# Tail weight halves in slots 12 to 17, and output bias additions on VectorE

## The edit

The six high halves go one to a slot into slots 12 to 17 on ScalarE, ahead of the slot's eighth exponential. The six low halves go into the same slots on VectorE, as the slot's last instruction. The four additions of the output bias row leave GpSimd for VectorE: two at the end of slot 30, two behind it. The amount of computation is the same.

```diff
--- before.py
+++ after.py
@@ -113,7 +113,7 @@
 
 
     PREP_AT = HEADS - 3
-    HIGH_AT = {(HEADS - 3, 1): 0, (HEADS - 3, 2): 1, (HEADS - 2, 0): 2, (HEADS - 2, 1): 3, (HEADS - 2, 2): 4}
+    HIGH_AT = {12: 0, 13: 1, 14: 2, 15: 3, 16: 4, 17: 5}
     GH = 4
     GROUPS = H // GH
     VUNITS = B * H
@@ -1276,11 +1276,11 @@
 
             def act_slot(u):
 
-                def tail_weights(part):
-                    if (u, part) == (HEADS - 3, 0):
+                def tail_weights():
+                    if u == HEADS - 3:
                         nc.scalar.mul(bo_diag[:, :], ident[:, :], bo_all[:, 0:1]).then_inc(tail_made, 1)
-                    if (u, part) in HIGH_AT:
-                        tail_high(HIGH_AT[u, part])
+                    if u in HIGH_AT:
+                        tail_high(HIGH_AT[u])
 
                 def project(half):
                     if projects(u):
@@ -1289,7 +1289,8 @@
                 project(0)
                 exponentials(u, 0)
                 exponentials(u, 1)
-                tail_weights(0)
+                if u == HEADS - 3:
+                    tail_weights()
                 exponentials(u, 2)
                 project(1)
                 exponentials(u, 3)
@@ -1298,18 +1299,17 @@
                     value_high(unit_in(u))
                 elif u == 0:
                     chunk_high(2)
-                tail_weights(1)
                 exponentials(u, 5)
                 exponentials(u, 6)
                 if u == 0:
                     chunk_high(3)
-                tail_weights(2)
+                if u in HIGH_AT:
+                    tail_weights()
                 exponentials(u, 7)
                 exponentials(u, 8)
 
             for u in range(HEADS - 1):
                 act_slot(u)
-            tail_high(5)
 
             def block_high(c, blk):
 
@@ -1559,6 +1559,14 @@
                 nc.vector.tensor_tensor(o_sb[:, par, js[0]:js[-1] + 1, c0:c0 + DH], src[:, :, 0:DH],
                                         o_den[:, g, :].unsqueeze(2).to_broadcast([P, n, DH]), ALU.mult).then_inc(o_ready, 1)
 
+            def add_output_row(c):
+
+                if c == 0:
+                    dve.wait_ge(row_made, 2)
+                tiles = slice(CT * c, CT * (c + 1))
+                nc.vector.tensor_tensor(x_sb[:, tiles, :], x_sb[:, tiles, :], bo_row[:, :].unsqueeze(1).to_broadcast([P, CT, E]), ALU.add)\
+                    .then_inc(bo_added, 1)
+
             def tail_norm():
 
                 dve.wait_ge(prep_full, 2)
@@ -1637,6 +1645,11 @@
                     bias_row()
                 outputs(1)
                 tail_weights(2)
+                if u in HIGH_AT:
+                    tail_low(HIGH_AT[u])
+                if u == HEADS - 2:
+                    add_output_row(0)
+                    add_output_row(1)
 
             nc.vector.memset(minus_half[:, :], -0.5).then_inc(half_ready, 1)
             nc.vector.memset(minus_halves[:, :], -0.5).then_inc(half_ready, 1)
@@ -1738,8 +1751,8 @@
 
             for u in range(HEADS - 1):
                 dve_slot(u)
-            for n in range(6):
-                tail_low(n)
+            add_output_row(2)
+            add_output_row(3)
 
             def block_low(c, blk):
 
@@ -2079,14 +2092,6 @@
                 nc.gpsimd.tensor_tensor(p_hl[:, u % 2, 1, cols], p32[:, ring_at(u, r), :], p_hl[:, u % 2, 0, cols], ALU.subtract)\
                     .then_inc(plo_done, 1)
 
-            def add_output_row(c):
-
-                if c == 0:
-                    pool.wait_ge(row_made, 2)
-                tiles = slice(CT * c, CT * (c + 1))
-                nc.gpsimd.tensor_tensor(x_sb[:, tiles, :], x_sb[:, tiles, :], bo_row[:, :].unsqueeze(1).to_broadcast([P, CT, E]), ALU.add)\
-                    .then_inc(bo_added, 1)
-
             def add_forward_row(y):
 
                 if y == 0:
@@ -2184,20 +2189,16 @@
             low(HEADS - 1, 2)
             low(HEADS - 1, 3)
             low(HEADS - 1, 4)
-            add_output_row(0)
             low(HEADS - 1, 5)
             low(HEADS - 1, 6)
             low(HEADS - 1, 7)
             low(HEADS - 1, 8)
-            add_output_row(1)
             steps_begin()
             steps_made(0)
             late_rstd(ln_of[1, 0])
             steps_made(1)
-            add_output_row(2)
             rows_zeroed()
             late_rstd(ln_of[1, 1])
-            add_output_row(3)
             steps_sloped(0)
             hidden_low(0, 0)
             add_forward_row(0)
```

## The program it belongs to

```python
x = x + attn_a(layernorm(x), Wq, Wk, Wv, bq, bk, bv, Wo, bo)    # causal, 16 heads of 64
x = x + ffn(layernorm(x), w1, b1, w2, b2)                       # width 512, relu
x = x + attn_b(layernorm(x), W_qk, W_v, alibi_slope)            # causal, one head of 128, ALiBi
x = x + ffn(layernorm(x), w1, b1, w2, b2)

def attn_a(x, ...):
    q, k, v = (einsum("bse,hed->bhsd", x, W) + b for W, b in ...)
    p = softmax(where(causal, q @ k.T / sqrt(64), -inf))
    return concat_heads(p @ v) @ Wo + bo
```

## Baseline

| | us |
|---|---|
| median of 3 runs | 563.49 |
| lowest, highest | 560.9, 563.72 |
| span of the profiled execution | 561.3 |
| TensorE matmul busy | 526.3 (94%) |
| VectorE busy | 446.3 (80%) |
| ScalarE busy | 469.0 (84%) |
| GpSimd busy | 453.8 (81%) |
| TensorE's share of the chain that ended last | 75% |

### Its profile

One profiled execution on the slowest core, in us unless ns is written; L12 is line 12 of the kernel. 1 busy time (PEld: TensorE's weight loads), 2 busy tenths in 40 slices (PEclk: granted clock), 3 DMA queues, 4 the chain that ended last, 5 costly groups with the idle time before them and its releaser, 6 DMA issues.

```text
span 561.3 us, 17932 instructions
## 1 busy us (share of the span) xinstructions
PE 526.3 (94%) x6864; PEld 371.1 (66%) x6864; DVE 446.3 (80%) x1382; ACT 469.0 (84%) x925; POOL 453.8 (81%) x447
## 2 busy tenths in 40 slices
PE   4888999999999999999999999998989998798897
PEld 3654666666666666766667666675679695656576
DVE  5878888888888888888888888887785575788943
ACT  3888998999988999989999899998973978573995
POOL 5678989888888888888888888888983977654885
PEclk9979999999999999999999999999999999998999
DMA  9442343332433324333243332435147100000002
GB/s 227 109 113 57 72 110 86 96 96 68 114 87 97 95 64 118 87 95 96 60 122 80 102 97 58 124 78 198 40 151 272 68 3 2 1 1 2 1 21 57
DMA packets 35461, 48.03 MB, mean 86 GB/s; under 512 B 10777, under 2 KB 16817, under 8 KB 35377
## 3 DMA queue, kind: packets, MB, share of 16 engines
q1 hardware_dynamic: 33264, 46.35, 30.2%
q10 hardware_dynamic: 2112, 0.54, 0.4%
HBM read 12.27 MB, written 9.44 MB: 39 GB/s over the span
## 4 chain that ended last, share of the span: by engine, by line
PE 75%; DVE 8%; issue 6%; ACT 5%; POOL 5%; DMA 1%; DVEq 0%; POOLq 0%; ACTq 0%
PE psum L562 11%; PE psum L620 10%; PE psum L621 10%; PE psum L516 7%; PE psum L518 6%; PE psum L517 6%; PE psum L600 6%; PE psum L602 6%; PE psum L601 6%; PE psum L623 2%; POOL h_lo L2146 1%; PE psum L781 1%; POOL rstd L2024 1%; ACT xn L1164 1%; DVE st_lo L1515 1%
## 5 line engine op out<-in xcount | busy, mean ns | idle before, releaser
L2079 POOL TENSOR_TENSOR p_hl<-p,p_hl 128x512 f16<-128x512 f32 x288 | 328.5, 1165 | 48.4 <-ACT p_hl L1264 44.6
L1532 DVE CUSTOM_DVE_ANT_0 max_junk<-psum,mask_s 128x1024 bf16<-128x1024 f32 (+7 forms) x256 | 190.4, 753 | 32.7 <-issue 32.6
L1263 ACT ACTIVATE p<-psum 128x512 f32<-128x512 f32 x288 | 175.9, 611 | 13.8 <-PE psum L623 12.2
L1264 ACT ACTIVATE p_hl<-psum 128x512 f16<-128x512 f32 x288 | 177.2, 615 | 0.0
L620 PE MATMUL psum<-q_hl,k_hh 128*128 128x512 f16 (+3 forms) x384 | 125.6, 327 | 0.5 <-ACT p_hl L1264 0.4
L600 PE MATMUL psum<-v_all,p_hl 128*128 128x65 f16 x1152 | 124.8, 193 | 1.1 <-POOL p_hl L2079 1.0
L601 PE MATMUL psum<-v_all,p_hl 128*128 128x64 f16 x1152 | 124.9, 192 | 0.0
L602 PE MATMUL psum<-v_all,p_hl 128*128 128x65 f16 x1152 | 124.4, 194 | 0.0
L621 PE MATMUL psum<-q_hm,k_l 128*128 128x512 f16 (+3 forms) x384 | 122.3, 327 | 0.0
L600 PEld LDWEIGHTS psum<-v_all,p_hl 128*128 128x128 f16 x1152 | 107.1, 98 | 16.1 <-POOL p_hl L2079 1.2
L601 PEld LDWEIGHTS psum<-v_all,p_hl 128*128 128x128 f16 x1152 | 106.2, 97 | 4.8
(11 more groups left out here) (206 smaller groups left out, 1109.1 us busy)
## 6 DMA issues: line engine op xcount, KB each, us to landing
k_hh<-st_hi SPq DMA_DIRECT2D x64, 128.0 KB, 2.3
o_scratch<-o_sb SPq DMA_DIRECT2D x16, 512.0 KB, 2.6
o_in<-o_scratch SPq DMA_DIRECT2D x8, 1024.0 KB, 8.6
q_hl<-st_hi SPq DMA_DIRECT2D x32, 128.0 KB, 2.4
q_hl<-st_lo SPq DMA_DIRECT2D x32, 128.0 KB, 2.4
k_l<-st_lo SPq DMA_DIRECT2D x32, 128.0 KB, 2.3
q_hm<-st_hi SPq DMA_DIRECT2D x32, 128.0 KB, 2.4
x_sb<-in_L_attn_a_x SPq DMA_DIRECT2D x4, 256.0 KB, 3.9
```

What stands on the lines that cost most here:

```text
L1263: nc.scalar.activation(p32[:, ring_at(u, r), :], src, ACT.Exp, scale=SCALE_A).then_inc(exp_done, 1)
L1264: nc.scalar.activation(p_hl[:, u % 2, 0, BANK * r:BANK * (r + 1)], src, ACT.Exp, scale=SCALE_A).then_inc(phi_done, 1)
L1532: nc.vector.tensor_tensor_reduce(out=max_junk[:, n % 2, 0:cols], in0=max_banks(v, j, 0, cols), in1=mask_s[:, S - cols:S], scale=1.0, scala ...
L2079: nc.gpsimd.tensor_tensor(p_hl[:, u % 2, 1, cols], p32[:, ring_at(u, r), :], p_hl[:, u % 2, 0, cols], ALU.subtract)\
```

## On the chip

New time over old: 1.0061, so slower.

| | before | after |
|---|---|---|
| median of 9 runs, us | 562.98 | 565.67 |
| lowest, highest, us | 560.77, 563.72 | 564.6, 568.6 |
| span of the profiled execution, us | 561.3 | 566.1 |
| TensorE matmul busy, us | 526.3 | 526.8 |
| VectorE busy, us | 446.3 | 450.0 |

The ratio after to before is 1.0061, 95% interval [1.0036, 1.0087]: slower by 0.6%. The profiled executions differ by 4.8 us, the lowest times by 3.8 us, the medians by 2.7 us.

What follows compares the result with a forecast made beforehand. The prediction took TensorE to set the pace in the slots receiving weights and GpSimd to set the end of slot 30. It summed 563.5 + 6 lost - 3.5 gained = 566 us, with a range of 561.5 to 570 us.

Steps and rivals of the forecast that it cites:

- That TensorE sets the pace in these slots: Slots receiving the weights: TensorE's matmuls run without a gap, so it has no idle time later to win losses back.
- The time to spare: Start of a slot: VectorE reads out the first maximum about 0.15 us before TensorE's matmul overwrites that bank.
- The loss: Slots following a low half: at most 8.2 us, some 3.5 us with short durations; 6 us taken as lost.
- The gain behind slot 30: End of slot 30, where GpSimd was taken to set the end: 3.5 us gained in all.
- The first term: End of slot 30: the bias addition ahead of GpSimd's last four subtractions goes away, gaining 1.3 us.
- The second term: End of slot 30: GpSimd's nine subtractions less disturbed by VectorE, though its four additions keep over half; 0.7 us gained.
- The third term: VectorE freed 1 to 2 us earlier, ScalarE without high halves in slots 29 and 30: about 1.5 us gained.
- The strongest way to the other side: Slots 12 to 17: low halves take 0.741 us, the loss is 3.5 us, the gain cancels it; time 563.5 us.

## Looking back

### Why the prediction was right in its time and wrong in its terms

The main cause of the measured outcome, 565.67 us against 562.98 us: six low halves of the weights on VectorE, each directly ahead of a slot's first row maximum, hold up TensorE's matmul for the second maximum, which overwrites the bank that VectorE has yet to read. The slots are 11.74 us long without them and 12.4 us (four) and 12.8 us (two) with them, 4.8 us together. By an estimate from the traces 3.4 us of these are time in which the low halves wait for a subtraction that GpSimd has under way (about 0.32 us each for the four of 128x512, 1.07 us for the two of 128x128). With the same low halves put ahead of the row of maxima instead, one slot later, the six slots lose 0.2 us and the kernel takes 559.89 us; with them one slot later in the old place it takes 566.42 us. With ScalarE's high halves alone in these slots no slot is longer and the kernel takes 561.36 us.

- That TensorE sets the pace in these slots, and that VectorE hands it the bank just in time, was right: its matmul for the second maximum now starts 0.67 and 1.07 us later, the recorded idle time ahead of it is 0.51 and 0.92 us, and no slot won any of it back. The time to spare was put at 0.15 us, which left out the 0.05 us between the end of VectorE's read and the matmul; it was about 0.10 us.
- The loss was put at 6 us and was 4.8 us. It was said that a full low half might cost up to 1.5 us and a small one 1.1 us, and that some waits would fall into gaps. The small ones cost 1.07 us each. The full ones cost 0.67 us each, since ScalarE's longer high half in the same slot moves GpSimd's subtractions so that one is nearly over when the low half comes (0.86 us instead of 1.64 us). With the low halves one slot later the fourth full one stood beside a small high half, took 1.67 us and cost 1.47 us.
- The gain behind slot 30, where the attention's last head is finished, was put at 3.5 us and was 0.94 us. This is the step that failed: it took GpSimd for the engine that sets the end there however much it is relieved. GpSimd's last subtraction could come no more than 1 us earlier, since ScalarE's last exponential, which it needs, starts 12.90 us behind VectorE's last row of maxima in the kernel before and in the changed one alike. The sum hadn't looked for this limit, and the trace of the kernel before had it: the exponential ended at 415.15 us, the subtraction began at about 416.2 us. The first term, 1.3 us for the bias addition that leaves GpSimd's queue, measured nothing: with the additions put back on GpSimd the kernel took 565.9 us, and from that row of maxima to the first result 25.32 us, as with the whole change. On VectorE each addition takes 1.6 us beside GpSimd, and eight of GpSimd's subtractions beside them take 1.30 us each against 1.12 us undisturbed, 1.4 us together, as much as the addition of 1.27 us that left the queue. The second term, 0.7 us for subtractions that VectorE disturbs less, was near in size on GpSimd itself (nine took 1.9 us more than undisturbed before, the eight take 1.4 us more now), but it ends at the same limit.
- The third term, 1.5 us for ScalarE's relief in slots 29 and 30 and for an earlier VectorE, measured 0.1 us for ScalarE: with the high halves alone in slots 12 to 17 the stretch shortened from 26.26 to 26.15 us, and ScalarE's last exponential started 13.79 us behind the row of maxima, not earlier but later than the 12.90 us before. The other 0.8 us of the gain came with the low halves that no longer stand behind slot 30, since it is there with the rows on either engine; no run moved the low halves away from there alone. The slots 29 and 30 keep their 11.70 and 11.60 us without ScalarE's high halves, so ScalarE doesn't set them; between 389 and 401 us of the kernel before TensorE waits three times for a maximum of VectorE, 1.4 us in all.
- That the predicted net of 2.5 us and time of 566 us agree with the measured median difference of 2.7 us and 565.67 us is luck. A loss put 1.2 us too high and a gain put 2.6 us too high partly cancel, and TensorE's clock moves the rest: the terms that the change itself moves add up to 4.82 - 0.94 = 3.9 us, as the lowest times show (564.6 against 560.77 us), while single runs of either kernel spread over 3 to 4 us.
- The strongest way to the other side, low halves of 0.741 us and a loss that the gain cancels, was near in its loss for the full ones (0.67 us instead of 0.6), too low for the small ones (1.07 us) and wrong in its gain. The 0.741 us was no undisturbed time: that low half, too, began 0.15 us before the end of a subtraction, as those of 0.75 us ahead of the row of maxima did.

The wait for GpSimd is described in the Trainium skill, "SBUF — State Buffer", section "Who interferes with whom": a VectorE instruction with two inputs in SBUF contends with a GpSimd instruction that reads SBUF. By the section "SBUF: two separate sides" of the same page of the Trainium skill, whichever of the two starts first holds the shared ports for its whole duration. The traces here agree: the same 128x128 instruction takes 0.35 us when it begins 0.2 us before the end of one of GpSimd's subtractions and 1.27 us when it begins just behind the start of one.

### What to carry to other kernels

Work put on an engine with idle time costs what it delays, not what it takes: ask, for the place in program order, who waits next for that engine and how much slack that one has (about 0.10 us at the start of the slot, against 0.54 us of idle time ahead of the row of maxima). A short VectorE instruction with two inputs in SBUF should be costed with the rest of the GpSimd instruction under way, and it slows GpSimd in return. So its cost can be estimated from the trace before the change only with the place in GpSimd's sequence at which it will begin. Before counting a gain from a relieved engine, look for the next limit behind it; here it was 1 us away.

### What the runs showed of the hardware

- The recorded duration of a VectorE instruction includes its wait for GpSimd: for one shape, 128x512 in float32 to float16, 0.75, 0.86 and 1.67 us, for 128x128 0.35 and 1.27 us. The smaller one can be the longer. Counted from the end of GpSimd's subtraction under way, the 36 low halves of the six traces are alike: 0.55 to 0.59 us for 128x512, 0.15 to 0.18 us for 128x128.
- The disturbance goes both ways: two of GpSimd's subtractions took 2.72 us instead of 2.27 us when a low half came in between.
- TensorE's granted clock falls in different places in different executions of nearly the same instructions. At the passage at 475 us it was 0.60 in the profile of the changed kernel, and 1.00 in the profiles of the kernel before and of the one with the bias additions back on GpSimd; ahead of it TensorE had been busy for 2.14 of 4 us in the one, and 2.15 of 4 us in the kernel before. Whether it falls there moved the later work by 1.4 us. From the first result added to x_sb to the last, the same work took 128.4 us where the clock didn't fall (the bias additions back on GpSimd), 131.1 us in the kernel before and 132.6 us in the changed one. It wasn't tried what decides it.
